# Softmax operands in unused PSUM columns, GpSimd's logit products behind the routing weights, projections and experts interleaved on TensorE

## The chip, the cores and the metric

One NeuronCore of a Trainium2 chip runs the whole program. The metric is the device time of one execution in microseconds (us), as the median of several.

## The reference

Images (64 of 128x128) become 64 tokens each, by a wavelet transform, a resize to 8x8 and a linear map. 32 text tokens per image follow, from a small tree network over 2048 structures. The sequence of 96 tokens of 64 channels then goes through a local attention and a mixture of experts:

```
h = concatenate([tokens(x), text(x_txt)])            # 64 x 96 x 64
h = h + attn(layernorm(h))
h = h + ffn(layernorm(h))
attn: for dilation d in (1, 2, 3): q, k, v = x @ Wqkv[i]
      logits over a window of 3 tokens at distance d, softmax over the 3,
      weighted sum of v; mean over the three dilations; @ Wproj + bproj
ffn:  router logits -> top 2 of 8 experts, softmax over the two;
      y = sum_e w_e * (gelu(xn @ W1[e] + b1[e]) @ W2[e] + b2[e])
```

## The kernel before

The code is written for each engine by hand: every engine has its own instruction stream, in program order, and the streams meet at semaphores. The first 120 us are the image transform and the text tree, which the change leaves alone. After them, 48 token positions (two halves of the batch on 128 partitions) are worked in 12 chunks of CH = 4 positions. The function `turn(k)` exists once on each of the four compute engines and is run for k = 0 to 14. It is a software pipeline: turn k does the attention of chunk k, the router of chunk k-1, the experts of chunk k-2, the last additions of chunk k-3, and the first norm and projections of chunk k+3 (while k is at most 8; in turns 9 and later that part is missing).

The parts of a turn that matter here, by engine:

- TensorE (PE). `hidden(k, q)` multiplies two experts' first layers (L1001, PS from z2T and w1g) into PSUM banks 2 and 3. `experts(k, q)` waits for two gelus, issues `hidden` for q+1, then the second layer of pair q (out of w2) into bank 4 or 5. `turned(k, q)` transposes that result back (L1022) once ScalarE has saved it. `add_values(k)` sums the nine value products by 18 identity matmuls (128x256). `transpose1` (L968) and `project` (384 columns a token, banks 1 and 7) serve chunk k+3. `transpose2` (L986) and `logits` serve the router. All plain matmuls carry the helper's line L785.
- ScalarE (ACT). Two gelus (L723) per pair of experts, `save_y2T` (L731), the second norm `z2_` (L715), a tanh for the softmax (L745), `save_zT` (L682), `save_uv` (L688), and for some chunks two halo copies (L693).
- VectorE (DVE). `scores(k)`: products for dilations 1 and 2 (L367), sums (L1235, L1238), maximum and subtraction (L1243, L1245); `weigh` (L1324) of expert pairs 2 and 3 of chunk k-3 between them. `attend(k)`: the softmax from the tanh (L1253 to L1263) and two value products (L371). `top2(k-1)` (L1286 to L1292), `weigh(k-2, 0)`, `combine` (L1329), `chosen`, `weigh(k-2, 1)`, `weights(k-1)` (L1308 to L1314), `stats2(k)`.
- GpSimd (POOL). `summed(k-3)` (L531 to L538) adds the four weighted expert pairs, `norm1(k+3)` and `norm2` (L508 to L513) make the norms' scale and shift, then one value product (L371) and one logit product of the next chunk (L367), in turns 0 to 3 four gathers of text rows (L491), and `bias` (L523).

TensorE's second layer of expert pair 2 waits for `weigh(k-2, 0)`:

```
if not (k == 0 and q < 2):
    pe.wait_ge(y_saved, k * (NE // 2) + q - 1)
```

The start of that matmul is called T0(k) here; in turn k it stands directly ahead of `add_values(k)`. GpSimd cannot start its logit product before `zs_ready`, which ScalarE gives at the end of its norm of chunk k+3.

The functions that the diff touches, and their callers:

Of the kernel before, what the change touches and what calls it, by code (L numbers as in the profile page):

```python
# [95 lines left out]
def build(nc, x):  # L96

    ctx = ExitStack()
    with ctx:
# [1347 lines left out]
```

## Time and profile before

| | us |
|---|---|
| median of 3 runs | 421.06 (420.88 to 421.7) |
| the profiled execution, its own time | 418.98 |
| its span, first to last instruction | 417.2 |
| PE busy | 315.7 (76%) |
| DVE busy | 258.8 (62%) |
| POOL busy | 225.5 (54%) |
| ACT busy | 197.5 (47%) |
| chain that ended last | PE 53%, ACT 16%, DVE 15%, issue 6%, POOL 6%, DMA 3% |

The execution's own time is 1.8 us more than its span; that part lies around the instructions. T0 falls at 169.71 us (k = 2), 191.99, 214.27, 236.54, 258.81, 282.11, 304.39, 328.27, 351.02 and 371.19 (k = 11), so one turn takes 20 to 24 us. A row in brackets at its end tells how long the engine stood idle before it and what ended that.

### The profile page before, as it was taken

To read this page: it belongs to the slowest core of one execution; us is meant where nothing else is said; L and a number is where in the kernel's file an instruction comes from. 1 tells how busy PE (TensorE), PEld (TensorE's weight loads), DVE (VectorE), ACT (ScalarE), POOL (GpSimd) and SP (SyncE) were. 2 spreads that over 40 slices of the span, in tenths; PEclk is the share of its full clock that TensorE was granted. 3 is DMA by queue.
4 is the path that set the end of the run, shared out by engine and by line. 5 is a ranking of instruction groups with operands and counts; after the bars stand their busy time and mean duration, and the time that the engine had idled before them with its cause. 6 is when DMAs were issued, how large, how long until landed. Compare 5 with 4: busy or idle time off the path is not lost.

```text
span 417.2 us, 6878 instructions
## 1 busy us (share of the span) xinstructions
PE 315.7 (76%) x2382; PEld 187.6 (45%) x2382; DVE 258.8 (62%) x802; ACT 197.5 (47%) x424; POOL 225.5 (54%) x272
## 2 busy tenths in 40 slices
PE   2588999698615577879796979788787877787771
PEld 1257789566414353525252534435352534353320
DVE  2244455403235868788887978787977778782611
ACT  0252342466411428465564748565747253535460
POOL 2003576526576676577966746564746464625133
PEclk9999998669955879999999999999999899999997
DMA  8971432000000000000000000000000000000000
GB/s 272 427 265 32 171 104 103 8 9 2 12 13 2 13 6 7 12 3 17 11 13 0 15 0 7 8 0 13 2 14 0 14 0 13 0 14 1 13 14 13
DMA packets 7234, 17.12 MB, mean 41 GB/s; under 512 B 3360, under 2 KB 5152, under 8 KB 6560
## 3 DMA queue, kind: packets, MB, share of 16 engines
q1 hardware_dynamic: 6112, 14.04, 9.8%
q10 hardware_dynamic: 576, 2.12, 1.3%
q0 software_dynamic: 512, 0.53, 0.7%
q8 instruction: 19, 0.31, 0.3%
q14 instruction: 15, 0.12, 0.1%
HBM read 14.52 MB, written 2.16 MB: 40 GB/s over the span
## 4 chain that ended last, share of the span: by engine, by line
PE 53%; ACT 16%; DVE 15%; issue 6%; POOL 6%; DMA 3%; ACTq 0%; POOLq 0%; DVEq 0%
PE PS L785 47%; PE PS L1022 5%; DVE img L371 4%; ACT img L723 4%; ACT img L731 3%; POOL rt L453 2%; DMA idrows<-idb 2%; DVE img L1324 2%; ACT reg L688 2%; ACT img L715 2%; ACT sq L634 1%; DVE v L1290 1%; PE PS L986 1%; ACT z1T L641 1%; ACT zT L682 1%
## 5 line engine op out<-in xcount | busy, mean ns | idle before, releaser
L785 PE MATMUL PS<-img,cst 128*128 128x256 f32 (+1 forms) x248 | 62.0, 476 | 14.3 <-DVE img L371 13.0
L723 ACT ACTIVATE img<-PS,wts 128x512 f32<-128x512 f32 x96 | 60.4, 680 | 25.0 <-PE PS L785 24.4
L785 PE MATMUL PS<-z2T,w1g 64*128 64x512 f32 x192 | 54.5, 640 | 17.7 <-ACT img L723 17.7
L785 PEld LDWEIGHTS PS<-img,cst 128*128 128x128 f32 (+1 forms) x248 | 45.4, 202 | 31.3 <-issue 23.1
L785 PE MATMUL PS<-img,wts 128*64 128x512 f32 x192 | 51.8, 618 | 8.6 <-DVE img L1324 8.6
L1324 DVE TENSOR_TENSOR img<-PS,wf 128x512 f32<-128x512 f32 x48 | 32.8, 683 | 22.8 <-PE PS L1022 22.7
L731 ACT ACTIVATE img<-PS,wts 128x512 f32<-128x512 f32 x48 | 32.9, 686 | 27.0 <-PE PS L785 27.0
L508 POOL TENSOR_SCALAR nm<-mm 128x4 f32<-128x4 f32 x24 | 10.1, 422 | 58.6 <-DVE mm L1281 46.6
L1022 PE MATMUL PS<-cst,img 128*128 128x128 f32 x192 | 31.3, 286 | 12.0 <-ACT img L731 12.0
L1172 DVE TENSOR_REDUCE ss<-sq 128x8 f32<-128x512 f32 (+2 forms) x24 | 11.1, 462 | 44.6 <-ACT sq L634 44.4
L785 PE MATMUL PS<-mv,zT 64*128 64x384 f32 x96 | 27.9, 567 | 13.7 <-ACT reg L688 6.7
L1022 PEld LDWEIGHTS PS<-cst,img 128*128 128x128 f32 x192 | 20.3, 140 | 38.6 <-ACT img L731 24.6
L367 POOL TENSOR_TENSOR plast<-reg,zall 128x768 f32<-128x768 f32 x12 | 23.4, 1950 | 18.0 <-ACT zall L700 18.0
L785 PEld LDWEIGHTS PS<-tab,reg 128*128 128x128 bf16 x768 | 30.5, 106 | 3.3 <-issue 3.1
L785 PE MATMUL PS<-tab,reg 128*128 128x64 bf16 x768 | 31.8, 204 | 0.0
L688 ACT COPY reg<-PS 128x384 f32<-128x384 f32 x48 | 20.6, 481 | 22.2 <-PE PS L785 22.2
L451 POOL TENSOR_SCALAR rt<-ss 128x8 f32<-128x8 f32 (+2 forms) x24 | 7.8, 326 | 43.0 <-DVE ss L1172 42.0
L785 PEld LDWEIGHTS PS<-z2T,w1g 64*128 64x128 f32 x192 | 14.8, 184 | 34.6 <-ACT img L723 30.6
L453 POOL TENSOR_TENSOR rt<-rt,nh 128x8 f32<-128x8 f32 (+2 forms) x24 | 29.2, 1217 | 2.0
L371 POOL TENSOR_TENSOR img<-at,reg 128x768 f32<-128x768 f32 x12 | 25.7, 2142 | 5.8 <-DVE at L1263 5.8
L371 DVE TENSOR_TENSOR img<-at,reg 128x768 f32<-128x768 f32 x24 | 28.3, 1222 | 0.4
L367 DVE TENSOR_TENSOR img<-reg,zall 128x768 f32<-128x768 f32 x24 | 26.9, 1122 | 0.0
(139 smaller groups left out, 600.9 us busy)
## 6 DMA issues: line engine op xcount, KB each, us to landing
reg<-idrows SPq DMA_DIRECT2D x6, 960.0 KB, 4.8
img<-in_img SPq DMA_DIRECT2D x4, 1024.0 KB, 11.5
reg<-idrows ACTq DMA_DIRECT2D x2, 960.0 KB, 11.2
out<-hall SPq DMA_DIRECT2D x24, 64.0 KB, 2.0
wts<-in_wts SPq DMA_DIRECT2D x1, 1391.0 KB, 20.6
roots<-fin SPq DMA_DIRECT2D x8, 64.0 KB, 1.6
tbl<-in_tbl SPq DMA_DIRECT2D x1, 289.0 KB, 2.8
hall<-roots,tok POOLq DMA_INDIRECT x16, 2.5
```

The lines of the kernel that those rows point to most:

```text
L367: return eng.tensor_tensor(out, u, window(D, zall, k * CH, i, 0), ALU.mult)
L371: return eng.tensor_tensor(products(i), a, window(2 * ND * D, uv, k * CH, i, D * (ND + i)), ALU.mult)
L453: pool.tensor_tensor(out, out, nh[:, 0:n], ALU.pow).then_inc(done, 1)
L508: n_pw.add(pool.tensor_scalar(nm[:, :], mm[:, :, 0], -1.0, None, ALU.mult))
L688: act.copy(uv[:, bass.ds(slot(chunk_of(n) * CH) + t, 1), :], PS[:, uv_banks(n)[t % 2], 0:2 * ND * D].unsqueeze(1)).then_inc(uv_saved, 1)
L715: i = act.activation(z2s[:, t, :, :], hall[:, bass.ds(k * CH + t, 1), :].to_broadcast([P, 2, D]), ACT.Identity, bias=nm2[:, t:t + 1], scal ...
L723: act.activation(hT[:, e % NHT, :, :], PS[:, 2 + e % 2, :].rearrange("p (t n) -> p t n", t=CH), ACT.Gelu, bias=b1[:, e:e + 1]).then_inc(h_ ...
L731: act.activation(y2T[:, q % 2, :], PS[:, 4 + q % 2, :], ACT.Identity, bias=b2c[:, q:q + 1]).then_inc(y2T_saved, 1)
L785: return pe.matmul(out, lhsT, rhs, start=start, stop=stop, skip_group_check=True)
L1022: i = pe.transpose(PS[:, 4 + q % 2, P * t:P * t + P], y2T[:, q % 2, P * t:P * t + P], ident[:, :])
L1172: dve.tensor_reduce(ss[:, a:a + n], sq[:, a:a + n, :], AX.X, ALU.add).then_inc(ss_done[lv], 1)
L1324: dve.tensor_tensor(split(ybuf[:, q, :]), split(PS[:, 4 + q % 2, :]), w, ALU.mult).then_inc(y_saved, 1)
```

## The change

1. Storage. The softmax's tiles `ex`, `at`, `mx`, `sm` move from SBUF to columns 384 and up of PSUM bank 1, which the projections (columns 0 to 383) leave unused. `lg` stays in SBUF. The layout becomes dilation first, token second. A new SBUF tile `den` holds the denominator, and a new SBUF tile `at2` the weights of dilation 3, which GpSimd reads; so VectorE's last softmax multiplication becomes two. `scores` gets a wait for `uv_saved` ahead of the first write to bank 1.
2. GpSimd's logit product of chunk k+1 gets a wait for the new semaphore `wf_ready`, which `weights(k-1)` on VectorE raises.
3. TensorE's order within a turn: `turned(k-2, 2)` stands ahead of the projections, the second layer of pair 3 between the two halves of the projections, and `hidden(k-1, 0)`, which opened the next turn, ahead of `turned(k-2, 3)`. ScalarE saves the expert result 3 between the two halves of `save_uv`.

```
-        lg = sb("lg", [P, CH, ND * KW])
-        ex = sb("ex", [P, CH, ND * KW])
-        at = sb("at", [P, CH, ND * KW])
-        mx = sb("mx", [P, CH * ND])
-        sm = sb("sm", [P, CH * ND])
+        NL = ND * CH * KW
+        lg = sb("lg", [P, NL])
+        at2 = sb("at2", [P, CH * KW])
+        den = sb("den", [P, NL])
+        side = PS[:, 1, 2 * ND * D:]
+        ex, at, mx, sm = side[:, 0:NL], side[:, NL:2 * NL], side[:, 2 * NL:2 * NL + CH * ND], \
+            side[:, 2 * NL + CH * ND:2 * NL + 2 * CH * ND]
...
         def value_products(eng, k, i):
-            a = ap_of(at[:, 0:1, KW * i:KW * i + 1], [[ND * KW, CH], [1, KW], [0, D]])
+            w = at[:, CH * KW * i:CH * KW * i + 1] if i < ND - 1 else at2[:, 0:1]
+            a = ap_of(w, [[KW, CH], [1, KW], [0, D]])
...
                 if has(k, 0, NCH - 2):
+                    if k > 0:
+                        pool.wait_ge(wf_ready, k)
                     last_products(k + 1)
...
                 if n1:
                     save_zT(k + 3)
-                    save_uv(k + 3, range(CH))
+                    save_uv(k + 3, (0, 1))
                 if ex_:
                     save_y2T(k - 2, 3)
+                if n1:
+                    save_uv(k + 3, (2, 3))
...
                 if ex_:
-                    if k > 2:
-                        pe.wait_ge(h_saved, (k - 2) * NE)
-                    hidden(k - 2, 0)
                     experts(k - 2, 0)
...
                 if n1:
                     transpose1(k + 3)
-                    project(k + 3, range(CH))
                 if ex_:
                     turned(k - 2, 2)
+                if n1:
+                    project(k + 3, (0, 1))
+                if ex_:
                     experts(k - 2, 3)
+                if n1:
+                    project(k + 3, (2, 3))
+                if rt_:
+                    if k > 1:
+                        pe.wait_ge(h_saved, (k - 1) * NE)
+                    hidden(k - 1, 0)
+                if ex_:
                     turned(k - 2, 3)
...
-                t = own.add(dve.tensor_reduce(mx[:, :], l3, AX.X, ALU.max))
+                t = own.add(dve.tensor_reduce(mx, l3, AX.X, ALU.max))
...
-                dve.tensor_tensor(a3, e3, rs[:, :].unsqueeze(2).to_broadcast([P, CH * ND, KW]), ALU.mult)\
-                    .then_inc(at_ready, 1)
+                n = CH * (ND - 1)
+                r3 = rs[:, :].unsqueeze(2).to_broadcast([P, CH * ND, KW])
+                dve.tensor_tensor(at2[:, :].rearrange("p (n k) -> p n k", k=KW), e3[:, n:, :], r3[:, n:, :], ALU.mult)
+                dve.tensor_tensor(a3[:, 0:n, :], e3[:, 0:n, :], r3[:, 0:n, :], ALU.mult).then_inc(at_ready, 1)
...
-                t = own.add(dve.tensor_tensor(wf[:, k % 2, :, :], se1[:, :, :], se2[:, :, :], ALU.add))
-                after(t)
+                dve.tensor_tensor(wf[:, k % 2, :, :], se1[:, :, :], se2[:, :, :], ALU.add).then_inc(wf_ready, 1)
+                dve.wait_ge(wf_ready, k + 1)
```

On TensorE, from the transposes of chunk k+3 to the next turn's hidden layer of pair 1, the kernel before has this (`mv,zT` is a projection, `img,wts` an expert's second layer, `z2T,w1g` a hidden layer, L1022 a transpose back):

```order
L968 MATMUL PS<-cst,zall 128x128
L785 MATMUL PS<-mv,zT 128x384 [waits uv_saved,zT_ready]
L785 MATMUL PS<-mv,zT 128x384 [waits uv_saved] x3
L1022 MATMUL PS<-cst,img 128x128 [waits y2T_saved]
L1022 MATMUL PS<-cst,img 128x128 x3
L785 MATMUL PS<-img,wts 64x512 [waits y_saved,h_saved]
L785 MATMUL PS<-img,wts 64x512
L1022 MATMUL PS<-cst,img 128x128 [waits y2T_saved]
L1022 MATMUL PS<-cst,img 128x128 x3
L785 MATMUL PS<-z2T,w1g 128x512 [waits h_saved]
L785 MATMUL PS<-z2T,w1g 128x512
L785 MATMUL PS<-z2T,w1g 128x512 [waits h_saved]
```

and the changed kernel this (its lines are numbered a few higher):

```order
L976 MATMUL PS<-cst,zall 128x128
L1030 MATMUL PS<-cst,img 128x128 [waits y2T_saved]
L1030 MATMUL PS<-cst,img 128x128 x3
L793 MATMUL PS<-mv,zT 128x384 [waits uv_saved,zT_ready]
L793 MATMUL PS<-mv,zT 128x384 [waits uv_saved]
L793 MATMUL PS<-img,wts 64x512 [waits y_saved,h_saved]
L793 MATMUL PS<-img,wts 64x512
L793 MATMUL PS<-mv,zT 128x384 [waits uv_saved,zT_ready]
L793 MATMUL PS<-mv,zT 128x384 [waits uv_saved]
L793 MATMUL PS<-z2T,w1g 128x512 [waits h_saved]
L793 MATMUL PS<-z2T,w1g 128x512
L1030 MATMUL PS<-cst,img 128x128 [waits y2T_saved]
```

The transpose of pair 2 moved up by four projections, the projections were split around the second layer of pair 3, and the next chunk's hidden layer 0 came ahead of the last transpose.

On ScalarE the same place, where two halo copies (`reg<-reg`) stand as well, reads before

```order
L682 COPY zT<-PS 128x256 [waits uv_done,ztp_done]
L688 COPY reg<-PS 128x384 [waits uv_done] x4
L693 COPY reg<-reg 64x3x192 [waits uv_saved]
L693 COPY reg<-reg 64x3x192
L731 ACTIVATE img<-PS,wts 128x512 [waits y2_done,y2T_done]
```

and in a turn of the changed kernel without halo copies

```order
L688 COPY zT<-PS 128x256 [waits uv_done,ztp_done]
L694 COPY reg<-PS 128x384 [waits uv_done] x2
L737 ACTIVATE img<-PS,wts 128x512 [waits y2_done,y2T_done]
L694 COPY reg<-PS 128x384 [waits uv_done] x2
L729 ACTIVATE img<-PS,wts 128x512 [waits y2T_done,h_done] x2
```

so the save of the expert result (L731, now L737) stands between the copies. Halo copies, where there are any, come behind the second two copies and so behind that save.

## Rows read from the trace of the kernel before

**Rows 1.** Stretches between T0: length, busy PE PEld DVE ACT POOL, PEclk, DMA, GB/s
```profile
214.27:236.54 22.27, 18.93 (x89) 9.56 (x89) 18.44 (x60) 12.99 (x29) 13.82 (x15) 1.00 0.03 7
258.81:282.11 23.30, 18.93 (x88) 9.56 (x88) 19.43 (x60) 15.16 (x33) 12.94 (x15) 1.00 0.03 7
304.39:328.27 23.88, 18.93 (x89) 9.56 (x89) 19.38 (x52) 12.99 (x28) 13.78 (x12) 1.00 0.02 6
328.27:351.02 22.75, 18.04 (x78) 9.65 (x78) 17.28 (x52) 9.70 (x20) 11.87 (x10) 0.92 0.03 6
351.02:371.19 20.17, 16.36 (x79) 8.47 (x79) 16.39 (x52) 9.71 (x20) 9.40 (x9) 1.00 0.03 8
```

**Rows 2.** Timeline of PE in turn 4 (start, length, instruction, idle before)
```profile
214.27 1.08 PE L785 MATMUL PS<-img,wts 128*64 128x512 f32 x4 [0.17 <-DVE img L1324]
...
220.11 0.92 PE L785 MATMUL PS<-mv,zT 64*128 64x384 f32 x4 [0.46 <-ACT zT L682]
221.59 1.29 PE L785 MATMUL PS<-mv,zT 64*128 64x384 f32 x4 [0.56 <-ACT reg L688]
...
225.26 0.66 PE L1022 MATMUL PS<-cst,img 128*128 128x128 f32 x4 [0.79 <-ACT img L731]
...
228.34 1.13 PE L785 MATMUL PS<-z2T,w1g 64*128 64x512 f32 x4 [1.37 <-ACT img L723]
```

**Rows 3.** Timeline of DVE in turns 4 and 5
```profile
215.45 1.81 DVE L1303 TENSOR_TENSOR se<-cst,i8f 128x32 f32<-128x32 f32 x1
...
218.37 0.19 DVE L1314 TENSOR_TENSOR wf<-se 128x32 f32<-128x32 f32 x1
...
223.50 0.69 DVE L1324 TENSOR_TENSOR img<-PS,wf 128x512 f32<-128x512 f32 x1 [1.45 <-PE PS L1022]
...
224.97 1.56 DVE L367 TENSOR_TENSOR img<-reg,zall 128x768 f32<-128x768 f32 x1
...
235.47 0.41 DVE L1292 TENSOR_TENSOR dm<-v 128x4 f32<-128x4 f32 x1
```

**Rows 4.** Timeline of POOL in turns 4 and 5
```profile
215.34 1.86 POOL L367 TENSOR_TENSOR plast<-reg,zall 128x768 f32<-128x768 f32 x1 [1.75 <-ACT zall L700]
...
223.76 0.73 POOL L523 TENSOR_TENSOR hall<-hall,wts 128x256 f32<-128x256 f32 x1
...
227.21 1.27 POOL L533 TENSOR_TENSOR img<-img 128x512 f32<-128x512 f32 x1 [1.50 <-DVE img L1324]
...
231.04 0.23 POOL L508 TENSOR_SCALAR nm<-mm 128x4 f32<-128x4 f32 x1 [0.40 <-DVE mm L1222]
...
232.74 0.98 POOL L513 TENSOR_TENSOR nm<-nm,r 128x4 f32<-128x4 f32 x1
233.67 2.19 POOL L371 TENSOR_TENSOR img<-at,reg 128x768 f32<-128x768 f32 x1
```

**Rows 5.** Timeline of ACT in turn 5, the second pair of gelus
```profile
229.72 1.25 ACT L723 ACTIVATE img<-PS,wts 128x512 f32<-128x512 f32 x2
```

**Rows 6.** Lines of DVE over the turns: ns least/median/most, first and last start
```profile
L1324 DVE TENSOR_TENSOR img<-PS,wf x48: 658/683/692, 169.0 to 409.6; 128x512 f32<-128x512 f32 x48
L367 DVE TENSOR_TENSOR img<-reg,zall x23: 923/948/1929, 119.6 to 360.2; 128x768 f32<-128x768 f32 x23
```

**Rows 7.** Timeline of POOL in turn 2, first of four gathers and what follows them
```profile
172.77 1.09 POOL L491 DMA_INDIRECT hall<-roots,tok  x1 [0.17 <-issue]
...
177.64 0.30 POOL L508 TENSOR_SCALAR nm<-mm 128x4 f32<-128x4 f32 x1
```

**Rows 8.** Timeline of DVE in turn 9
```profile
322.82 3.11 DVE L371 TENSOR_TENSOR img<-at,reg 128x768 f32<-128x768 f32 x2
...
326.54 1.07 DVE L1292 TENSOR_TENSOR dm<-v 128x4 f32<-128x4 f32 x1
```

**Rows 9.** Timeline of POOL in turn 9
```profile
325.08 2.51 POOL L367 TENSOR_TENSOR plast<-reg,zall 128x768 f32<-128x768 f32 x1
```

**Rows 10.** Timeline of PE at T0 of turn 11
```profile
371.19 1.08 PE L785 MATMUL PS<-img,wts 128*64 128x512 f32 x4 [1.66 <-DVE img L1324]
```

More of the change, by code:

```diff
@@ L291, in build @@
         apl_ready = sem("apl_ready")
+        wf_ready = sem("wf_ready")
         av_done = sem("av_done")
@@ L689, in save_uv @@
                              PS[:, uv_banks(n)[t % 2], 0:2 * ND * D].unsqueeze(1)).then_inc(uv_saved, 1)
-                if n in halo_copies:
+                if n in halo_copies and CH - 1 in some:
                     act.wait_ge(uv_saved, n * CH + CH)
@@ L744, in turn @@
                     act.wait_ge(sm_ready, k + 1)
-                    act.activation(ex[:, :, :], lg[:, :, :], ACT.Tanh, scale=0.5).then_inc(ex_ready, 1)
+                    act.activation(ex, lg[:, :], ACT.Tanh, scale=0.5).then_inc(ex_ready, 1)
                 if ex_:
@@ L1223, in stats1, with logits_of @@
                 i.then_inc(var1, 1)
+            def logits_of(i):
+                return lg[:, CH * KW * i:CH * KW * i + CH * KW].rearrange("p (t k) -> p t k", k=KW)
             def scores(k):
@@ L1234, in scores @@
                         after(t)
-                        t = own.add(dve.tensor_reduce(lg[:, :, KW * i:KW * i + KW], products(i), AX.X, ALU.add))
+                        t = own.add(dve.tensor_reduce(logits_of(i), products(i), AX.X, ALU.add))
                     else:
                         dve.wait_ge(sp_ready, k + 1)
-                        t = own.add(dve.tensor_reduce(lg[:, :, KW * i:KW * i + KW],
+                        t = own.add(dve.tensor_reduce(logits_of(i),
                                                       plast[:, :].rearrange("p (t k d) -> p t k d", t=CH, k=KW),
@@ L1241, in scores @@
                 after(t)
-                l3 = lg[:, :, :].rearrange("p t (i k) -> p (t i) k", k=KW)
-                t = own.add(dve.tensor_reduce(mx[:, :], l3, AX.X, ALU.max))
+                dve.wait_ge(uv_saved, upto(k, 3) * CH)
+                l3 = lg[:, :].rearrange("p (n k) -> p n k", k=KW)
+                t = own.add(dve.tensor_reduce(mx, l3, AX.X, ALU.max))
                 after(t)
-                dve.tensor_tensor(l3, l3, mx[:, :].unsqueeze(2).to_broadcast([P, CH * ND, KW]), ALU.subtract)\
+                dve.tensor_tensor(l3, l3, mx.unsqueeze(2).to_broadcast([P, CH * ND, KW]), ALU.subtract)\
                     .then_inc(sm_ready, 1)
@@ L1249, in attend @@
                 dve.wait_ge(ex_ready, k + 1)
-                e3 = ex[:, :, :].rearrange("p t (i k) -> p (t i) k", k=KW)
-                a3 = at[:, :, :].rearrange("p t (i k) -> p (t i) k", k=KW)
-                t = own.add(dve.tensor_scalar(at[:, :, :], ex[:, :, :], -1.0, 1.0, ALU.mult, ALU.add))
+                e3 = ex.rearrange("p (n k) -> p n k", k=KW)
+                a3 = at.rearrange("p (n k) -> p n k", k=KW)
+                t = own.add(dve.tensor_scalar(den[:, :], ex, -1.0, 1.0, ALU.mult, ALU.add))
                 after(t)
-                t = own.add(dve.reciprocal(at[:, :, :], at[:, :, :]))
+                t = own.add(dve.reciprocal(den[:, :], den[:, :]))
                 after(t)
-                t = own.add(dve.scalar_tensor_tensor(ex[:, :, :], ex[:, :, :], 1.0, at[:, :, :], ALU.add, ALU.mult))
+                t = own.add(dve.scalar_tensor_tensor(ex, ex, 1.0, den[:, :], ALU.add, ALU.mult))
                 after(t)
-                t = own.add(dve.tensor_reduce(sm[:, :], e3, AX.X, ALU.add))
+                t = own.add(dve.tensor_reduce(sm, e3, AX.X, ALU.add))
                 after(t)
-                t = own.add(dve.reciprocal(rs[:, :], sm[:, :]))
+                t = own.add(dve.reciprocal(rs[:, :], sm))
                 after(t)
-                dve.tensor_tensor(a3, e3, rs[:, :].unsqueeze(2).to_broadcast([P, CH * ND, KW]), ALU.mult)\
-                    .then_inc(at_ready, 1)
+                n = CH * (ND - 1)
+                r3 = rs[:, :].unsqueeze(2).to_broadcast([P, CH * ND, KW])
+                dve.tensor_tensor(at2[:, :].rearrange("p (n k) -> p n k", k=KW), e3[:, n:, :], r3[:, n:, :], ALU.mult)
+                dve.tensor_tensor(a3[:, 0:n, :], e3[:, 0:n, :], r3[:, 0:n, :], ALU.mult).then_inc(at_ready, 1)
                 dve.wait_ge(at_ready, k + 1)
```

## The prediction, made before the changed kernel ran

> **What bounds the kernel now.** I first read the chain that ended last. Nothing outside the turns is touched, so the question is how long a turn takes. I cut the trace at T0, the second layer of expert pair 2 on TensorE, and read the stretches [rows 1]: 22.27 us in the plain case, 23.30, 23.88 and 22.75 in three others, 20.17 where projections are missing. Column two says that TensorE is busy 18.93 of 22.27 us; it is nearest to being the bound, yet idle for 3.3 us a turn.
>
> The timeline of TensorE shows where [rows 2]: 0.46 us for the copy of zT, 0.56 for the first copies of the projections, 0.79 for the save of expert result 3, 1.37 for the first two gelus, 0.17 at T0 for VectorE's weighing. The first four add up to 3.18 us and all stand where item 3 of the change works.
>
> VectorE has 18.44 us of work, but its timeline [rows 3] shows instructions that are long for no reason of their own: L1303 takes 1.81 us and ends (217.26) as GpSimd's logit product ends (215.34 + 1.86 = 217.20) [rows 4]. L367 takes 1.56 us, while its median is 0.948 [rows 6]; `dm` (L1292, four elements) takes 0.41 us and ends at 235.88, GpSimd's value product at 233.67 + 2.19 = 235.86 [rows 4]. So two-operand instructions in SBUF wait for GpSimd's. L1324, which reads PSUM and SBUF, took 658 to 692 ns in all 48 cases [rows 6]: it is never held. The reverse exists: GpSimd's L513 took 0.98 us at 232.74 behind VectorE's value product [rows 4]. In turn 9 both meet on the path: two value products take 3.11 us (two free ones some 1.9, a little less than one L367 median each, doubled) and `dm` 1.07 [rows 8], behind GpSimd's value and logit products in a row [rows 9].
>
> **The change, part by part.** I walk one plain turn from T0 = 0.
>
> *TensorE.* Hidden layer 1 of the next chunk now starts at 228.34 - 214.27 = 14.07 us. In the new order the transpose of pair 2 fills the wait for zT, the second layer of pair 3 that for the copies, and the projections and hidden 0 that for save 3: 1.81 us of gaps go. Hidden 0 also comes ahead of a transpose (0.66 [rows 2]), so its gelus start earlier: it ends at 9.7, two gelus take 1.25 [rows 5] and the transpose ends at 10.3, so about 0.8 of the 1.37 us stays. The second projection pair takes 0.92 instead of 1.29, since both its banks are free when it starts [rows 2]. 14.07 - 1.81 - 0.55 - 0.37 = 11.3, and with 0.2 from overlapping starts 11.1. From hidden 1 to the next T0 are 236.54 - 228.34 = 8.20 us, less 0.17 idle: TensorE's floor is 19.1 us a turn.
>
> *GpSimd.* With TensorE's gaps gone GpSimd's chain to `dm` ends last. From `bias` (223.76) to T0 (236.54) are 12.78 us. Of these go: 1.50 us wait for `weigh` of pair 3 [rows 4] (the transposes that it needs come 2.4 and more us earlier), 0.40 wait for the statistics, 0.78 hold of L513 (0.98 against some 0.2), because the value products read PSUM. That leaves 10.10 us. But `bias` starts 0.6 us later than now: VectorE no longer waits 1.45 us for pair 2 [rows 3], so its second L367 falls onto GpSimd's last small step of `norm2` and holds it. 223.76 - 214.27 + 0.6 + 10.1 = 20.2 us. GpSimd's value product still holds `dm`, since `dm` stays in SBUF, and `weigh` follows `dm`. So a plain turn takes 20.2 us instead of 22.27, 2.1 saved.
>
> *Logit product behind the weights.* `wf` is made at 218.56 - 214.27 = 4.3 us, 1.6 of them the hold of L1303. Now the weights come first, at 2.7, and the product runs to 4.5, while VectorE waits for the attention sum anyway (it idles there now). GpSimd's next work begins near 7 us in both. What queues behind the waiting product is `norm2` and, in turns 0 to 3, four gathers. The gathers take 177.64 - 172.77 = 4.87 us [rows 7] and now end at 9.3 instead of 7.9, so `norm2` ends near 11.8 and the turn takes 11.8 + 10.1 = 21.9 us: turns 2 and 3 save only 0.4 each. Cost where GpSimd is not the bound: nothing.
>
> *PSUM tiles.* L1245, L1257 and the value products are no longer held by GpSimd. One instruction of about 0.2 us is added in the softmax. The trace shows no VectorE write to PSUM. For reads, L367 (768 elements, SBUF, 0.948 us) and L1324 (512, PSUM, 0.683) differ by 0.265 us; 256 elements at L367's 1.23 ns each, an upper bound since it holds a fixed part, are 0.316, so a PSUM read costs at most 0.05 us more [rows 6]. I take 0. As other end, for the unseen writes too, I take twice that bound, 0.1 us for each of the ten instructions with a PSUM operand. In plain turns about 1 us of that lies beside GpSimd's chain (VectorE's products end at 17.8, `dm` is held until 19.5), so it costs there nothing; in the six other turns it costs up to 1 us each. The Trainium skill speaks against this part: "VectorE: DVE Perf Modes", the section on the TRN2 errata, gives VectorE a fixed 58 cycles from SBUF and 120 from PSUM; by that estimate it would be 65 ns an instruction, 0.65 us a turn. The rows above bound the difference at 50 ns, below that.
>
> *The wait for uv_saved* in `scores`: those copies end near 9.6 us, the maximum starts near 12.8. Nothing.
>
> **The sum**, by stretches from T0(k) to T0(k+1):
> - up to T0(2): turns 0 and 1 lose 0.2 each by the added instruction; in turn 2 the hold of the value products goes (1.2 less the wait for the logits behind it, 0.9). +0.5
> - k = 2, 3 (gathers): 0.4 + 0.4
> - k = 4, 5, 7: 3 x 2.07 = 6.2
> - k = 6: 23.30 to 20.3 (two halo copies now stand ahead of the gelus, GpSimd's chain is as long): 3.0
> - k = 8: turn 9 has no first norm, so GpSimd is early and TensorE's floor holds, 23.88 to 19.2: 4.7
> - k = 10: without projections only 0.35 of the gelus' lead survives, since z2 waits for `norm2` there; the 1.66 us for the held weighing [rows 10] goes: 20.17 to 18.2, 2.0
> - k = 9 has the same shape, 18.2. Before it took 22.75, at a granted clock of 0.92 [rows 1]; with TensorE's long idle ahead of it gone I expect 1.0: 4.5
> - turns 11 and 12: 0.79 and 1.37 of waits stand there too; 1.4 each: 2.8
>
> Sum 24.5 us. Against the profiled execution's own 418.98 this is 394.5; the median of the runs is 421.06, 2.1 above it, and I keep that distance: **396.5 us**.
>
> **The rivals.**
> - *The hold stays.* If a value product with its weights in PSUM still shares something with GpSimd, L513 stays held (0.8 in five turns) and the products stay at 3.11 in turns 2, 6, 9, 10, 11 (1.2 in four that count). For it: the large operand is still in SBUF. Against: L1324 [rows 6]. Gain 24.5 - 4 - 4.8 = 15.7, 405 us.
> - *PSUM operands cost.* 0.1 us each: 6 turns x 1.0 = 6 less, 402.5. By the skill's figure it would be about 4 less, were the errata table right for these small instructions.
> - *GpSimd is not the bound*, because its products or the ysum steps run shorter without VectorE's traffic: TensorE's floor, 19.1, in all plain turns: 4 x 1.1 and 2 x 1.5 more in the gather turns, 389.
> - *Slower.* Ten PSUM instructions on VectorE's chain per turn, about 2 us of gain and 1 us of slack: from 0.3 us extra for each, a small one going from 0.2 to 0.5, all gain is eaten, and at 0.4 the time is some 12 x 1 us more, 433. A round trip of write and dependent read in PSUM is what the trace does not show. Against it: every PSUM reader in it is normal.
> - *Nothing happens*: the chain through VectorE would have to hold 22.27 us without TensorE's gaps; but 1.45 us of its time is a wait for TensorE and 1.6 + 0.6 + 0.6 are holds.
>
> **How the numbers follow.** Forecast (392 to 401) 0.62; hold stays 0.13; PSUM cost 0.12; TensorE's floor 0.07; slower 0.04; no change 0.02. The range takes in the second and third and most of the fourth: 390 to 408. Within 0.2% is what a measurement here cannot tell from no change: faster 0.94, same 0.02, slower 0.04.
>
> **What would show it.** Right: T0 to T0 of 20.2 us for k = 4, 5, 7, 21.9 for k = 2, 3, 18.2 for k = 9, 10; value products under 1 us each always; L1303 at 0.18; GpSimd's logit product starting behind `wf`; GpSimd in the chain just ahead of `dm`; TensorE's only wait of note before T0 one of about 1 us for the weighing. Wrong: a value product of 2 us, small PSUM instructions above 0.25 us, or a plain turn above 21.

## The result, and the profile after

| | us |
|---|---|
| changed kernel, median of 4 runs | 394.26 (393.49 to 396.66) |
| kernel before beside it, median of 4 runs | 421.38 (420.88 to 422.49) |
| ratio | 0.936, 95% interval 0.932 to 0.941 |
| profiled execution, its own time and its span | 394.02 and 392.2 |

The change makes the kernel 27 us faster. The forecast was 396.5, in a range of 390 to 408. Profile against profile the gain is 418.98 - 394.02 = 24.96 us, and the sum in the prediction had 24.5. That agreement is partly luck, as the stretches show: terms that were too small and too large nearly cancel. Most of the 2.2 us between forecast and median is no term of the sum: the prediction kept a distance of 2.1 us between profile and median, and in the changed kernel it is 0.24.

Ratios here and below compare undisturbed executions alone, while medians are of all; of part 1 alone, two of four executions, the profiled one among them, were in a slower state, and so its ratio says more than its median.

The page of the changed kernel, busy time by engine (share of the span, instructions), and the chain that ended last:

```profile
PE 309.2 (79%) x2382; PEld 184.2 (47%) x2382; DVE 232.4 (59%) x814; ACT 198.4 (51%) x424; POOL 215.4 (55%) x272
...
PE 49%; DVE 15%; ACT 12%; POOL 11%; issue 8%; DMA 3%; POOLq 0%; ACTq 0%; DVEq 0%
```

VectorE has 12 instructions more and 26.4 us less busy time; GpSimd does the same work in 10.1 us less. Nothing was taken from their work: those were holds, in which an instruction is shown as running while it waits for one of the other engine. The chain gives more to GpSimd than before, 11% for 6%.

The stretches from T0 to T0, as before (length, busy PE, PEld, DVE, ACT, POOL, granted clock, DMA share, GB/s), for k = 2, 4, 6, 8 and 9:

```profile
170.31:191.55 21.24, 18.18 (x91) 9.38 (x89) 16.32 (x59) 13.08 (x29) 16.38 (x19) 1.00 0.03 7
...
212.78:232.32 19.54, 18.07 (x89) 9.39 (x89) 16.02 (x61) 13.01 (x29) 12.89 (x15) 1.00 0.03 8
...
252.14:273.92 21.78, 19.57 (x89) 9.51 (x89) 15.49 (x61) 15.42 (x33) 12.88 (x15) 0.92 0.03 7
...
293.45:312.25 18.80, 18.00 (x88) 9.38 (x88) 14.59 (x53) 12.58 (x27) 11.25 (x11) 1.00 0.03 7
312.25:330.59 18.34, 16.34 (x81) 8.47 (x79) 14.50 (x53) 9.85 (x19) 10.57 (x10) 1.00 0.04 8
```

| stretch | before | predicted | after | gain predicted | gain |
|---|---|---|---|---|---|
| start to T0(2) | 169.71 | 169.2 | 170.31 | 0.5 | -0.6 |
| k = 2 and 3 | 22.28 each | 21.9 | 21.24, 21.23 | 0.8 | 2.1 |
| k = 4 and 7 | 22.27, 22.28 | 20.2 | 19.54, 19.53 | 4.1 | 5.5 |
| k = 5 | 22.27 | 20.2 | 19.82 | 2.1 | 2.45 |
| k = 6 | 23.30 | 20.3 | 21.78 | 3.0 | 1.5 |
| k = 8 | 23.88 | 19.2 | 18.80 | 4.7 | 5.1 |
| k = 9 | 22.75 | 18.2 | 18.34 | 4.5 | 4.4 |
| k = 10 | 20.17 | 18.2 | 18.33 | 2.0 | 1.8 |
| T0(11) to the end | 46.01 | 43.2 | 43.28 | 2.8 | 2.7 |

TensorE in turn 4, which answers to [rows 2] (start, length, instruction, idle before):

```profile
212.78 1.08 PE L793 MATMUL PS<-img,wts 128*64 128x512 f32 x4 [1.12 <-DVE img L1345]
...
218.63 0.92 PE L793 MATMUL PS<-mv,zT 64*128 64x384 f32 x4
...
221.23 1.02 PE L793 MATMUL PS<-z2T,w1g 64*128 64x512 f32 x4
...
223.62 1.13 PE L793 MATMUL PS<-z2T,w1g 64*128 64x512 f32 x4 [0.78 <-ACT img L729]
```

The waits of 0.46, 0.56 and 0.79 us are gone, and of the 1.37 us for the gelus 0.78 is left (0.8 predicted). Hidden layer 1 starts 223.62 - 212.78 = 10.84 us after T0 (11.1 predicted). What TensorE waits for now is T0 itself: 1.12 us for VectorE's weighing, where it had been 0.17.

VectorE in turns 4 and 5, which answers to [rows 3]:

```profile
213.97 0.18 DVE L1324 TENSOR_TENSOR se<-cst,i8f 128x32 f32<-128x32 f32 x1
...
215.26 0.19 DVE L1335 TENSOR_TENSOR wf<-se 128x32 f32<-128x32 f32 x1
...
221.94 0.95 DVE L370 TENSOR_TENSOR img<-reg,zall 128x768 f32<-128x768 f32 x1
...
228.32 1.82 DVE L375 TENSOR_TENSOR img<-PS,reg 128x768 f32<-128x768 f32 x2
...
230.75 0.91 DVE L1313 TENSOR_TENSOR dm<-v 128x4 f32<-128x4 f32 x1
231.58 0.68 DVE L1345 TENSOR_TENSOR img<-PS,wf 128x512 f32<-128x512 f32 x1
```

GpSimd in the same turns, which answers to [rows 4]:

```profile
215.53 1.81 POOL L370 TENSOR_TENSOR plast<-reg,zall 128x768 f32<-128x768 f32 x1 [3.42 <-DVE wf L1335]
...
222.13 0.82 POOL L517 TENSOR_TENSOR nm<-nm,r 128x4 f32<-128x4 f32 x1
222.91 0.72 POOL L527 TENSOR_TENSOR hall<-hall,wts 128x256 f32<-128x256 f32 x1
...
229.92 0.20 POOL L517 TENSOR_TENSOR nm<-nm,r 128x4 f32<-128x4 f32 x1
230.17 1.47 POOL L375 TENSOR_TENSOR img<-at,reg 128x768 f32<-128x768 f32 x1
```

Read the two beside each other. The one-hot product (now L1324) takes 0.18 us instead of 1.81, and GpSimd's logit product starts only at 215.53, behind `wf`. GpSimd's L517 at 222.13 still takes 0.82 us behind VectorE's L370 (221.94 + 0.95 = 222.89): this is the hold that the prediction expected to move here. At 229.92 the same instruction takes 0.20 us (0.98 before) beside VectorE's value products, whose weights are in PSUM. `dm` (L1313) is long again: it ends at 231.66, and GpSimd's value product at 230.17 + 1.47 = 231.64. Weighing starts behind `dm`, and T0 behind weighing. So GpSimd's chain does set a plain turn, as forecast. But its value product takes 1.47 us, not 2.19.

Over all turns (ns least/median/most, first and last start):

```profile
L375 DVE TENSOR_TENSOR img<-PS,reg x24: 947/952/958, 129.0 to 346.3; 128x768 f32<-128x768 f32 x24
...
L375 POOL TENSOR_TENSOR img<-at,reg x12: 1472/1474/1477, 129.5 to 345.7; 128x768 f32<-128x768 f32 x12
...
L1264 DVE TENSOR_TENSOR lg<-lg,PS x12: 191/191/193, 126.3 to 343.3; 128x36 f32<-128x36 f32 x12
```

No value product of VectorE is held any more, where two took 3.11 us [rows 8]. With a small operand in PSUM it takes a median of 952 ns; the same product with its weights in SBUF took 957 in the kernel before. The subtraction whose broadcast operand moved to PSUM takes 191 ns; before, the shortest of the twelve took 197. PSUM costs nothing that can be read here. The Trainium skill, "VectorE: DVE Perf Modes", section "The TRN2 errata — SBUF-src ops pay a fixed extra latency per instruction", gives VectorE 58 cycles from SBUF and 120 from PSUM, which by estimate would put 65 ns on such an instruction; this case's rows show no such addition, 952 against 957.

### The profile page after: what moved, and what is told of

It reads as the page before. It is cut to its first block, busy times and chain, and to the rows that moved or that the text cites. A ratio compares the mean times of both kernels' runs of the same rounds, so it can differ in the third digit from the quotient of the medians.

```text
span 392.2 us, 6911 instructions
## 1 busy us (share of the span) xinstructions
PE 309.2 (79%) x2382; PEld 184.2 (47%) x2382; DVE 232.4 (59%) x814; ACT 198.4 (51%) x424; POOL 215.4 (55%) x272
## 4 chain that ended last, share of the span: by engine, by line
PE 49%; DVE 15%; ACT 12%; POOL 11%; issue 8%; DMA 3%; POOLq 0%; ACTq 0%; DVEq 0%
PE PS L793 45%; PE PS L1030 3%; ACT img L729 3%; POOL rt L457 2%; DMA idrows<-idb 2%; POOL r L515 2%; POOL hall L495 2%; DVE img L375 2%; ACT img L721 1%; ACT sq L640 1%; DVE img L370 1%; ACT reg L694 1%; DVE img L1345 1%; DVE lg L1253 1%; DVE st L1299 1%
## 5 line engine op out<-in xcount | busy, mean ns | idle before, releaser
L793 PE MATMUL PS<-img,cst 128*128 128x256 f32 (+1 forms) x248 | 60.3, 469 | 14.5 <-DVE img L375 13.1
L729 ACT ACTIVATE img<-PS,wts 128x512 f32<-128x512 f32 x96 | 60.4, 680 | 10.1 <-PE PS L793 9.6
L793 PEld LDWEIGHTS PS<-img,cst 128*128 128x128 f32 (+1 forms) x248 | 44.2, 197 | 31.0 <-issue 23.2
L793 PE MATMUL PS<-img,wts 128*64 128x512 f32 x192 | 53.1, 633 | 3.8 <-DVE img L1345 3.8
L370 POOL TENSOR_TENSOR plast<-reg,zall 128x768 f32<-128x768 f32 x12 | 21.7, 1811 | 40.6 <-DVE wf L1335 40.4
L737 ACT ACTIVATE img<-PS,wts 128x512 f32<-128x512 f32 x48 | 32.8, 684 | 19.3 <-PE PS L793 19.3
L1186 DVE TENSOR_REDUCE ss<-sq 128x8 f32<-128x512 f32 (+2 forms) x24 | 11.1, 462 | 44.6 <-ACT sq L640 44.5
L1030 PEld LDWEIGHTS PS<-cst,img 128*128 128x128 f32 x192 | 20.7, 140 | 24.5 <-issue 15.0
L793 PEld LDWEIGHTS PS<-tab,reg 128*128 128x128 bf16 x768 | 29.3, 103 | 3.3 <-issue 3.1
L793 PE MATMUL PS<-mv,zT 64*128 64x384 f32 x96 | 25.1, 566 | 6.9 <-ACT reg L694 3.0
L793 PE MATMUL PS<-tab,reg 128*128 128x64 bf16 x768 | 30.4, 201 | 0.0
L793 PEld LDWEIGHTS PS<-img,wts 128*64 128x64 f32 x192 | 9.6, 136 | 37.2 <-issue 24.0
L1296 DVE TENSOR_TENSOR hall<-hall,PS 128x256 f32<-128x256 f32 x12 | 5.1, 421 | 36.6 <-PE PS L793 36.6
L793 PE MATMUL PS<-opab,reg 128*128 128x64 bf16 x224 | 26.2, 201 | 0.0
## 6 DMA issues: line engine op xcount, KB each, us to landing
img<-in_img SPq DMA_DIRECT2D x4, 1024.0 KB, 11.1
reg<-idrows ACTq DMA_DIRECT2D x2, 960.0 KB, 11.1
wts<-in_wts SPq DMA_DIRECT2D x1, 1391.0 KB, 20.2
```

The lines of the kernel that those rows point to most:

```text
L370: return eng.tensor_tensor(out, u, window(D, zall, k * CH, i, 0), ALU.mult)
L729: act.activation(hT[:, e % NHT, :, :], PS[:, 2 + e % 2, :].rearrange("p (t n) -> p t n", t=CH), ACT.Gelu, bias=b1[:, e:e + 1]).then_inc(h_ ...
L737: act.activation(y2T[:, q % 2, :], PS[:, 4 + q % 2, :], ACT.Identity, bias=b2c[:, q:q + 1]).then_inc(y2T_saved, 1)
L793: return pe.matmul(out, lhsT, rhs, start=start, stop=stop, skip_group_check=True)
L1030: i = pe.transpose(PS[:, 4 + q % 2, P * t:P * t + P], y2T[:, q % 2, P * t:P * t + P], ident[:, :])
L1186: dve.tensor_reduce(ss[:, a:a + n], sq[:, a:a + n, :], AX.X, ALU.add).then_inc(ss_done[lv], 1)
```

## The experiments

Eleven kernels, each beside the kernel before on the same chip (its medians there were 421.19, 419.26 and 421.07 in the three groups). The times move by 1 to 2% from one execution to the next, much of it ahead of the turns: in the profiles the first attention sum of TensorE, behind 130 us of nearly the same code, starts between 129.4 and 132.9 us, and T0(2) lies between 167.1 and 173.0. The stretches from T0 to T0 are therefore the sharper measure, apart from those with a lowered clock.

### Each part alone

**Part 1 alone**, the PSUM tiles and `at2`, put into the kernel before:

```
-        ex = sb("ex", [P, CH, ND * KW])
+        side = PS[:, 1, 2 * ND * D:]
+        ex, at, mx, sm = side[:, 0:NL], ...
```

> The kernel before with part 1 alone (PSUM tiles, den, at2, new layout). If the storage frees VectorE's products from GpSimd's: no value product above 1 us, T0 of turns 2, 6, 9, 10 and 11 earlier by 0.8 to 2.4 us each, plain turns unchanged at 22.1 to 22.3 since TensorE's gaps remain; some 6 to 8 us less than before, 413 to 415. If PSUM operands cost 0.1 us each: 2 to 3 us less only. If the hold stays: no change, 421.

Measured: 410.99 us (405.1 to 413.28), ratio 0.969 (0.960 to 0.978), a gain of 10 us by the medians and 13 by the ratio, where 6 to 8 were expected; the stretches from T0(2) to T0(11) give 8.5. Its stretches k = 3 and k = 9:

```profile
194.53:216.57 22.04, 18.86 (x90) 9.56 (x89) 17.52 (x61) 13.00 (x29) 17.09 (x19) 1.00 0.06 13
...
327.98:347.04 19.06, 16.36 (x79) 8.47 (x79) 15.13 (x53) 9.74 (x20) 10.53 (x10) 1.00 0.03 8
```

The part gains little where TensorE's gaps are in the way (22.04) and 3.7 us in turn 9, where the products had been held on the path. No value product takes over 0.96 us. The rival that the hold stays falls. GpSimd's value product takes 1.47 us in all twelve cases already here.

**Part 2 alone**, GpSimd's logit product behind the weights:

```
+                    if k > 0:
+                        pool.wait_ge(wf_ready, k)
                     last_products(k + 1)
```

> The kernel before with part 2 alone (the logit product waits for the routing weights). L1303 or L1308 never held; plain turns unchanged at 22.27, since VectorE only waits longer for the attention sum. Turns 9 and 10 lose the second hold of dm (0.9 each), perhaps the clock dip behind it (1.7): 2 to 4 us less, 417 to 419. If GpSimd's deferral harms in turns 2 and 3 (gathers end 1.4 later): up to 1 us of that given back.

Measured: 415.43 us (414.96 to 417.99), ratio 0.989 (0.984 to 0.995): a gain under 2%, 5.8 us by the medians, 4.5 by the ratio and 3.5 by the stretches, where 2 to 4 were expected. Stretch k = 9 (k = 8 takes 22.98 us):

```profile
327.23:347.39 20.16, 16.35 (x78) 8.47 (x78) 16.38 (x52) 9.68 (x20) 11.21 (x10) 1.00 0.03 7
```

Plain turns stay at 22.27: there the hold of L1303 was covered. What it brings, it brings in turns 8 and 9, and the low clock of k = 9 [rows 1] is gone.

**Part 3 alone**, the order on TensorE and ScalarE:

```
                 if ex_:
                     turned(k - 2, 2)
+                if n1:
+                    project(k + 3, (0, 1))
+                if ex_:
                     experts(k - 2, 3)
+                if n1:
+                    project(k + 3, (2, 3))
+                if rt_:
+                    hidden(k - 1, 0)
```

> The kernel before with part 3 alone (orders of TensorE and ScalarE). If GpSimd's chain is the bound once the gaps are gone: plain turns near 21.0 (20.2 and the 0.8 by which L513 is held), turns 8 to 10 still with 3.11 us for two value products and the held dm, 20 to 21.5 each, tail 2.8 less; together some 12 to 15 less, 406 to 409. If TensorE's gaps were all that mattered: 19.1 a plain turn, below 400.

Measured: 404.82 us (402.17 to 407.06), ratio 0.961 (0.954 to 0.968). A plain stretch, and k = 9:

```profile
229.60:249.74 20.14, 18.07 (x88) 9.38 (x88) 18.24 (x60) 14.14 (x31) 13.54 (x15) 1.00 0.03 7
...
312.33:336.50 24.17, 19.50 (x78) 10.14 (x78) 17.35 (x52) 9.84 (x20) 11.87 (x10) 0.85 0.03 6
```

The new order alone gives 2.1 us in a plain turn. My expectation was 21.0 for it: I had L513 held as before. But GpSimd is later here, and L513 (246.72 us) falls just between VectorE's two value products and takes 0.20 us. In k = 9 and 10 (23.13) the order alone loses 1.4 and 3.0 us: TensorE waits 2.83 and 2.67 us at the T0 that opens them, for the weighing behind held instructions, and the granted clock falls to 0.85 and 0.87. The tail (44.97, clock 0.92) gains 1.0 us of the 2.8 expected.

**Parts 1 and 2 together:**

> The kernel before with parts 1 and 2. Alone they gave 10.2 and 5.8 us, but both of them remove the same held instructions in turns 9 to 11 (value products, dm, the clock dip of 1.7 us). If each takes away waits of its own: 405. If they overlap there: some 11 to 13 us together, 408 to 410; plain turns stay at 22.0, since TensorE's gaps remain.

Measured: 410.57 us (408.03 to 412.27), ratio 0.975 (0.969 to 0.981). The stretches of the kernels side by side:

| us from T0 to T0 | before | 1 | 2 | 1, 2 | 3 | all |
|---|---|---|---|---|---|---|
| plain | 22.27 | 22.04 | 22.27 | 22.04 | 20.14 | 19.54 |
| k = 8 | 23.88 | 22.65 | 22.98 | 22.04 | 21.71 | 18.80 |
| k = 9 | 22.75 | 19.06 | 20.16 | 18.44 | 24.17 | 18.34 |
| k = 10 | 20.17 | 18.44 | 20.17 | 18.45 | 23.13 | 18.33 |

Parts 1 and 2 take away the same hold in turns 8 and 9. By their times the two together can't be told from part 1 alone (410.57 and 410.99); their stretches are 1.2 us shorter, where part 2 alone gave 3.5. And part 3 needs part 1 in the last turns. The single gains are no decomposition of the whole. By the medians they add up to 10.2 + 5.8 + 16.4 = 32.4 us for 27. From T0(2) to T0(11) they add up to 8.5 + 3.5 + 10.9 = 22.9, as much as the whole change gives there, but that is chance: an overlap of parts 1 and 2 (9.7 together) is made up for by what part 3 loses without part 1.

### The changed kernel with one thing taken back

**Softmax tiles in SBUF**, with the same layout and instructions:

```
-        side = PS[:, 1, 2 * ND * D:]
+        side = sb("side", [P, 2 * NL + 2 * CH * ND])
```

> The changed kernel with the tile called side in SBUF instead of PSUM, all else kept. It prices the hold: if the PSUM operand is what frees the products, L517 on GpSimd is held again (0.8 a turn) and value products take 3.1 us for two where GpSimd starts between them: 400 to 405. GpSimd's value product, 1.47 us in the changed kernel against 2.07 to 2.19 before: if the layout of its weights made it shorter it stays 1.47 here; if it was VectorE's traffic, it is back at 2.1. If PSUM has no part in the gain: 394.

Measured: 408.84 us (406.2 to 410.02), ratio 0.970 (0.964 to 0.975): PSUM is worth some 14 us in the changed kernel. Stretches k = 3 and 5 (k = 9 takes 21.87 us, clock 0.92):

```profile
192.29:218.03 25.74, 22.64 (x88) 11.30 (x88) 18.84 (x73) 14.40 (x32) 18.44 (x20) 0.80 0.06 11
...
239.82:260.02 20.20, 18.07 (x89) 9.39 (x89) 16.47 (x61) 14.13 (x31) 13.60 (x15) 1.00 0.03 7
```

Much of this is clock. In k = 3 the granted clock is 0.50 from 208.22 to the end of the stretch, behind a wait of 1.81 us for the second norm, where the changed kernel waits 0.64 and keeps its clock. From T0(2) to T0(11) the profiled execution is 14.6 us longer than the changed kernel's, and TensorE's busy time, which a lower clock lengthens, is 7.9 us of that (168.7 against 160.8); it has the lowest mean clock of the four. So holds and waits are some 7 us of it, and the rest is the clock. The holds are back, on both engines. Value products over all turns, and in turn 9:

```profile
L375 DVE TENSOR_TENSOR img<-side,reg x24: 951/959/2230, 130.8 to 361.3; 128x768 f32<-128x768 f32 x24
...
L375 POOL TENSOR_TENSOR img<-at,reg x12: 1471/2074/2185, 131.8 to 360.6; 128x768 f32<-128x768 f32 x12
...
318.31 3.10 DVE L375 TENSOR_TENSOR img<-side,reg 128x768 f32<-128x768 f32 x2
```

The same kernel also tells why GpSimd's product became short. Its `at2` and its layout are those of the changed kernel, yet the median is 2074 ns. VectorE's pair of products and GpSimd's product in two turns, GpSimd's rows behind:

```profile
210.76 1.83 DVE L375 TENSOR_TENSOR img<-side,reg 128x768 f32<-128x768 f32 x2
...
235.98 1.83 DVE L375 TENSOR_TENSOR img<-side,reg 128x768 f32<-128x768 f32 x2
```

```profile
213.81 1.47 POOL L375 TENSOR_TENSOR img<-at,reg 128x768 f32<-128x768 f32 x1
...
237.00 2.14 POOL L375 TENSOR_TENSOR img<-at,reg 128x768 f32<-128x768 f32 x1
```

At 213.81 VectorE's pair was over (212.59), and the product takes 1.47 us. At 237.00 the second of the pair was still running, to 237.81. If GpSimd's product is held until then and needs 1.47 us of its own, it ends at 239.28; it ends at 239.14. GpSimd's L517 in the changed kernel is 0.14 early in the same way: 222.13 + 0.82 less its own 0.20 is 222.75, and VectorE's L370 ends at 222.89. So 1.47 us is the product's own length, and 2.19 in the kernel before was 1.47 and 0.72 of hold. Part 3 alone settles it for the old tile and the old layout too: eleven of its twelve products take 2.07 to 2.19 us, and one that starts after VectorE's pair (206.19 + 1.82 = 208.01) takes 1.48:

```profile
209.24 1.48 POOL L371 TENSOR_TENSOR img<-at,reg 128x768 f32<-128x768 f32 x1
```

Turn 9 above is the same from both sides: GpSimd's product starts in the trace at 318.53, just behind the start of VectorE's first, and runs to 320.60, and VectorE's second ends at 321.41, 0.81 us after it.

Instructions with one SBUF input are held as well. With the tiles in SBUF the first step of the softmax in turn 9, a TENSOR_SCALAR, takes 1.03 us and ends at 316.67, as GpSimd's L539 does (316.63); with its input in PSUM it takes at most 0.20 in all twelve cases of the changed kernel:

```profile
315.64 1.03 DVE L1272 TENSOR_SCALAR den<-side 128x36 f32<-128x36 f32 x1 [0.30 <-ACT side L751]
```

```profile
315.36 1.27 POOL L539 TENSOR_TENSOR ysum<-ysum,img 128x512 f32<-128x512 f32 x1
```

The Trainium skill, "SBUF — State Buffer", section "Who interferes with whom", says that VectorE and GpSimd share a port pair that is an exclusive lock; that VectorE with two SBUF inputs contends for it with a GpSimd instruction that reads SBUF; and that VectorE with at most one SBUF input does not, unless it runs in a mode that uses both ports, as `tensor_scalar` can. These rows agree: a product with two SBUF inputs takes up to 2.2 us, all 24 with one take 0.95 to 0.96, and the TENSOR_SCALAR above is held.

A plain turn is 20.19 us here (k = 7) and 19.53 in the changed kernel: the difference, 0.66, is as large as that of the two products.

**Without part 2's wait:**

```
-                    if k > 0:
-                        pool.wait_ge(wf_ready, k)
```

> The changed kernel without part 2 (no wait for the routing weights). In plain turns GpSimd's logit product holds L1324 or L1329 by some 1.6 us again, but VectorE then waits 1.0 instead of 2.6 us for the attention sum: no difference. In turns 2 and 3 the gathers start and end 1 us or more earlier, so T0 comes earlier there by up to 1 us each. In turns 9 and 10 the logit product follows GpSimd's value product at once and holds dm: 0.5 to 1 us later each. Sum within 1.5 us of the changed kernel, 393 to 396. If part 2 is worth here what it is worth alone (5.8), 400.

Measured: 394.92 us (393.68 to 396.68), ratio 0.941 (0.936 to 0.945), no difference from the changed kernel's 0.936 (0.932 to 0.941). Stretches k = 2 and 9:

```profile
172.96:193.59 20.63, 18.18 (x90) 9.38 (x88) 17.57 (x59) 13.06 (x29) 17.13 (x19) 1.00 0.04 8
...
314.29:333.27 18.98, 16.41 (x78) 8.48 (x78) 15.17 (x53) 9.86 (x20) 10.51 (x10) 1.00 0.03 8
```

Part 2 is worth nothing here, against 3 to 6 us alone. The wait costs 0.6 us in each of k = 2 and 3, where the gathers queue behind the waiting product, as predicted; it gives 0.6 us in each of k = 8 and 9 (19.42 and 18.98 without it). In plain turns nothing (19.52).

### What sets the turns now

**Weighing first.** The T0 wait says that `weigh(k-2, 0)` is late only because `top2(k-1)`, with the held `dm`, stands ahead of it on VectorE. It needs nothing of `top2`:

```
+                if ex_:
+                    weigh(k - 2, 0)
                 if rt_:
                     top2(k - 1)
-                if ex_:
-                    weigh(k - 2, 0)
```

> The changed kernel with VectorE's weigh of pair 0 ahead of top2 instead of behind it; nothing left out. If the held dm is what ends last before T0, TensorE's waits there (1.12, 1.12, 0.66, 0.24, 0.66) vanish, plain turns take 18.9 and the turns with gathers 20.1: 3.8 us less, 390 to 391. If GpSimd's chain limits the turn in another place as well (its value product for the sum): less than 1 us.

Measured: 390.56 us (389.92 to 392.07), ratio 0.931 (0.926 to 0.935). A plain turn, and in k = 3 what waits now:

```profile
212.68:231.47 18.79, 17.99 (x90) 9.38 (x88) 15.84 (x62) 12.99 (x28) 13.31 (x16) 1.00 0.03 9
...
206.25 0.66 PE L994 MATMUL PS<-cst,img 128*128 128x128 f32 x4 [1.64 <-ACT img L721]
```

T0 has no wait in any turn. A plain turn falls to 18.79 us, with 17.99 us of work for TensorE in it; so the bound in plain turns was GpSimd's product by way of `dm`. The stretches with gathers differ: k = 2 takes 19.46 and k = 3 still 21.05, where 20.1 was expected of both. In k = 3 TensorE waits 1.64 us for ScalarE's second norm, which itself waited 2.13 us for GpSimd's L517 behind the gathers.

**Halo copies later.** In turn 6 the changed kernel has this on TensorE, and ahead of the gelus on ScalarE this:

```profile
264.38 1.79 PE L793 MATMUL PS<-z2T,w1g 64*128 64x512 f32 x4 [2.19 <-ACT img L729]
266.11 1.97 PE L793 MATMUL PS<-img,wts 128*64 128x512 f32 x4
```

```profile
261.67 1.37 ACT L699 COPY reg<-reg 64x576 f32<-64x576 f32 x2
```

Two copies stand ahead of the gelus, 1.37 us. TensorE waits 2.19 us, and its next matmuls take 1.79 and 1.97 us instead of 1.13 and 1.08. Edit: the copies leave `save_uv` and come behind the next turn's tanh.

```
+                if has(k, 1, NCH - 3):
+                    halo_values(k + 2)
```

> The changed kernel with ScalarE's halo copies of the values put behind the next turn's softmax tanh; nothing left out. If it was they that made the wait of 2.19 us for the gelus in turn 6, that wait is 0.8 again and the dip of TensorE's clock behind it (1.8 us) is gone or elsewhere: the turn takes 19.6 to 20 instead of 21.78, 392 to 393. If the dip has nothing to do with that wait it stays.

Measured: 392.14 us (389.54 to 393.24), ratio 0.933 (0.928 to 0.939). Turn 6:

```profile
253.08:272.66 19.58, 18.13 (x88) 9.38 (x88) 16.03 (x61) 15.21 (x33) 12.88 (x15) 1.00 0.03 8
...
263.92 1.13 PE L799 MATMUL PS<-z2T,w1g 64*128 64x512 f32 x4 [0.78 <-ACT img L733]
```

k = 6 goes from 21.78 to 19.58: the wait is 0.78 us and the clock stays at 1.00. k = 5, which had one such copy (0.67 us), goes from 19.82 to 19.52.

**Gelu's table early.** In turn 2 a table load of ScalarE stands ahead of the first gelus, and TensorE waits for them. The changed kernel there:

```profile
160.78 1.13 PE L793 MATMUL PS<-z2T,w1g 64*128 64x512 f32 x4 [2.35 <-ACT img L729]
161.84 1.54 PE L793 MATMUL PS<-img,wts 128*64 128x512 f32 x4
...
164.36 1.79 PE L793 MATMUL PS<-z2T,w1g 64*128 64x512 f32 x4
```

Edit: a gelu of four elements ahead of the turns, where ScalarE has time.

```
+            act.activation(th[:, :], b1[:, 0:CH], ACT.Gelu)
```

> The changed kernel with a gelu of four elements ahead of the turns, so that the table is loaded while ScalarE idles; nothing left out. The wait of 2.35 us in turn 2 becomes 1.1, and if the dip of the clock behind it (1.6 us) comes from that wait it goes as well: T0(2) earlier by 1.3 to 2.9 us, 391 to 393. If the softmax's tanh needs another table, a load of 1.28 us shows up in turn 0 to 2 and nothing is gained.

Measured: 390.12 us (389.75 to 391.49), ratio 0.931 (0.927 to 0.936), T0(2) at 167.69 instead of 170.31; 0.5 us of that was there before the edit could act (the first attention sum starts at 129.63 instead of 130.12). The load of 1.28 us now stands at 119.43, and no second one follows, so the softmax's tanh works from the same table. The first wait in turn 2, and turn 6, where nothing was edited:

```profile
159.24 1.13 PE L794 MATMUL PS<-z2T,w1g 64*128 64x512 f32 x4 [1.35 <-ACT img L729]
...
249.46:269.67 20.21, 18.00 (x89) 9.38 (x89) 15.50 (x61) 15.17 (x33) 12.87 (x15) 1.00 0.03 7
...
261.70 1.13 PE L794 MATMUL PS<-z2T,w1g 64*128 64x512 f32 x4 [2.18 <-ACT img L729]
```

That last pair separates two costs. TensorE waits 2.18 us in turn 6 as in the changed kernel (2.19), but the clock stays at 1.00 and the turn takes 20.21 us instead of 21.78. So of turn 6's excess the fallen clock is 1.57 us and the wait some 0.6 (20.21 against 19.58).

**All three edits:**

> The changed kernel with weigh ahead of top2, the halo copies later and the early table together. If the three remove different waits: 3.8 + 2.2 + 4.1 = 10 less than the changed kernel, 384 to 385. If they all mostly change where the clock dips fall: 388 to 390.

Measured: 385.29 us (384.53 to 386.0, 6 runs), ratio 0.917 (0.913 to 0.920): 9 us faster than the changed kernel by the medians. k = 4:

```profile
207.92:226.72 18.80, 18.00 (x90) 9.38 (x89) 15.87 (x62) 12.99 (x28) 13.34 (x16) 1.00 0.04 9
```

**The same without part 2's wait:**

> The same without part 2. With weigh ahead of top2 the held dm no longer sets T0, so the wait for the routing weights has nothing left to save, while in turns 2 and 3 it starts the gathers later, and norm2 behind them sets TensorE's wait of 1.64 us (seen with weigh ahead of top2 in turn 3). So 1 to 2 us less than all three edits with it. If part 2 still protects VectorE elsewhere: 1 us more.

Measured: 385.49 us (383.55 to 386.95, 6 runs), ratio 0.916 (0.912 to 0.921), no difference. From T0(2) to T0(11) its profile has 171.08 us against 172.31, most of it in k = 3 (20.05 against 21.05), but T0(2) came at 169.66 instead of 167.14. Whether it is really a microsecond better stays open.

## Why the prediction was right, step by step

**TensorE's gaps.** Right in place and size: 3.18 us of waits became 0.78, hidden 1 at 10.84 (11.1). The wait of 1.12 us at T0 was forecast as well.

**The hold between the engines.** Right for what the change frees. Part 1 alone frees the value products, SBUF tiles in the changed kernel bring back 3.10 us in turn 9 [rows 8], and L517 falls from 0.98 to 0.20. The step was too narrow in one thing: it spoke of two-operand instructions, and in the kernel before VectorE's L1308, a TENSOR_SCALAR with one operand in SBUF, was held too (1.38 us at 171.26 against its median of 0.16, ending at 172.64 as GpSimd's L367 did at 172.61). That changed no term of the sum.

**GpSimd's chain sets a plain turn.** Right in its order, with one term mis-sized. From `bias` to T0 the step had 10.10 us; it is 232.32 - 222.91 = 9.41. I had carried the value product over at 2.19 us [rows 4], and it takes 1.47. The prediction took the hold off L513, which runs beside VectorE's first value product, and did not see that the same row's next line, beside the second, was held as well: 2.19 is 1.47 + 0.72. It named shorter GpSimd products as a rival (389) and set them apart as a whole case; they came, and five stretches (k = 2 to 5 and 7) gained 3.0 us more than forecast. That rival's floor of 19.1 was not reached, since GpSimd's chain was still the longer; moving the weighing ahead of `dm` reached 18.79.

**The logit product behind the weights.** `wf` and the gathers did what was said, but the step credited it as a part of the gain that it isn't. Without the wait the time is the same: -0.6 in each of two turns, +0.6 in each of two others. In plain turns L1303's hold, though gone, was covered before and after: 22.27 with and without the wait in the kernel before, 19.54 and 19.52 in the changed one.

**PSUM operands cost.** This fell: 952 and 191 ns. The slower rival fell with it; the added multiplication costs 0.07 us (0.30 instead of 0.23 from the last multiplications to the value products), and turn 1's attention sum started at 147.94 against 147.98.

**Turn 6** failed. The forecast was 20.3 and it took 21.78. The step says that the halo copies stand ahead of the gelus, and then compares only lengths of GpSimd's chain. The wait of 2.19 us for the gelus could have been worked out as TensorE's (0.78 + 1.37), and gave some 0.6 us; the other 1.57 is the clock, which fell behind that wait here and did not behind one of 2.18 in the kernel with the early table. The forecast had no term for it.

**The start** failed in sign: +0.5 forecast, -0.6 measured. In turn 2 the value products are free, 1.82 us at 165.22, but VectorE then waits for TensorE's router logits:

```profile
168.77 0.19 DVE L1307 TENSOR_TENSOR rl<-PS,br 128x32 f32<-128x32 f32 x1 [1.73 <-PE PS L793]
```

TensorE was late because its matmuls ran up to 1.6 times as long there (the rows behind the 2.35 us wait above; the granted clock was 0.70 from 160.78 to 166.50). The kernel before had a wait of 2.29 us at that place without such a stretch. With part 1 alone the order on TensorE and the wait of 2.29 us are the same, and the matmuls behind it did take 1.60 and 1.73 us. So this miss is a clock that may or may not fall, and not a wait that was mis-sized.

**Turns 8 to 12**: 18.80, 18.34, 18.33 and 43.28 against 19.2, 18.2, 18.2 and 43.2. Near enough, and the clock of k = 9 came back to 1.00 as expected.

Misses of +3.0 (the product), -1.5 (turn 6) and -1.1 (the start) add up, with tenths elsewhere, to the +0.5 by which the sum was off. That they nearly cancel is luck.

## What to carry to other kernels

Where VectorE and GpSimd hold each other, look at both ends of every instruction on both engines, and take the hold off all of them: one that is always held has no short case in the trace to betray it. One small operand in spare PSUM columns ended the hold of each instruction that reads it, at no cost here; `dm`, which stayed in SBUF, was still held. And when an engine's order changes, work out each wait that this makes for the engine behind it; three cheap edits of that kind (weighing ahead of an unrelated held instruction, copies behind the gelus, a table loaded early) gave 9 us more.
